# Cross attention with turned scores, maxima subtracted in PSUM, division behind the values; split key projections in self attention

**Profile.** One profiled execution on the slowest core, in us unless ns is written; L12 is line 12 of the kernel. 1 busy time (PEld: TensorE's weight loads), 2 busy tenths in 40 slices (PEclk: granted clock), 3 DMA queues, 4 the chain that ended last, 5 costly groups with the idle time before them and its releaser, 6 DMA issues.

```text
span 213.7 us, 4477 instructions; the slowest of 8 cores (211.3 to 213.7 us)
## 1 busy us (share of the span) xinstructions
PE 198.4 (93%) x1464; PEld 153.1 (72%) x1464; DVE 157.0 (73%) x404; ACT 135.8 (64%) x409; POOL 122.8 (57%) x214
## 2 busy tenths in 40 slices
PE   8998999999999999999999999699977999999884
PEld 8876377756776688787878778487655586878773
DVE  2189667997889437977646888636979849799995
ACT  2100435756457766888678799976898766765660
POOL 0356636784569437755754796658799738016500
PEclk9999999999999999999999999889999599999999
DMA  5875951583023295100000084000000000000002
GB/s 143 196 251 150 221 139 48 134 237 89 0 64 87 50 298 125 49 5 0 0 3 0 2 246 153 3 2 0 0 3 0 3 2 0 0 3 2 0 3 98
DMA packets 13063, 15.01 MB, mean 70 GB/s; under 512 B 2672, under 2 KB 9584, under 8 KB 13040
## 3 DMA queue, kind: packets, MB, share of 16 engines
q1 hardware_dynamic: 12848, 14.46, 24.7%
q10 hardware_dynamic: 192, 0.26, 0.5%
HBM read 10.00 MB, written 0.52 MB: 49 GB/s over the span
## 4 chain that ended last, share of the span: by engine, by line
PE 65%; DVE 19%; ACT 9%; issue 3%; POOL 1%; DVEq 0%; ACTq 0%; POOLq 0%
PE out_bank L633 6%; PE pair L633 5%; PE turned L682 5%; PE score L668 4%; PE y L698 4%; PE turned L1274 4%; ACT x_prob L1046 3%; PE out_bank L602 3%; PE turned L756 3%; DVE f_act_out L1745 2%; DVE x_nmax L1133 2%; PE y L1290 2%; PE out_bank L604 2%; PE out_bank L603 2%; PE pair L668 2%
## 5 line engine op out<-in xcount | busy, mean ns | idle before, releaser
L949 POOL TENSOR_SCALAR x_prob<-x_prob,x_rden 128x256 f32<-128x256 f32 x64 | 31.8, 510 | 16.6 <-DVE x_rden L1138 16.6
L373 POOL TENSOR_TENSOR s_rotated<-s_straight,s_crossed 128x512 f32<-128x512 f32 x16 | 20.4, 1276 | 18.1 <-DVE s_crossed L517 18.0
L381 POOL TENSOR_SCALAR s_prob<-s_prob,s_rden 128x128 f32<-128x128 f32 x32 | 18.5, 578 | 17.7 <-DVE s_rden L552 17.6
L1274 PE MATMUL turned<-ident,x_prob 128*128 128x128 f32 x128 | 21.7, 298 | 3.5 <-POOL x_prob L949 1.9
L1046 ACT ACTIVATE x_prob<-score,x_nmax 128x256 f32<-128x256 f32 x44 | 20.9, 489 | 4.7 <-DVE x_nmax L1133 4.7
L441 ACT ACTIVATE s_prob<-score,s_nmax 128x128 f32<-128x128 f32 x21 | 7.9, 375 | 21.9 <-DVE s_nmax L546 21.9
L1274 PEld LDWEIGHTS turned<-ident,x_prob 128*128 128x128 f32 x128 | 14.4, 148 | 10.2 <-POOL x_prob L949 5.0
L546 DVE TENSOR_REDUCE s_nmax<-score 128x1 f32<-128x128 f32 (+1 forms) x42 | 12.9, 348 | 6.9 <-PE score L671 6.8
L633 PE MATMUL out_bank<-s_xt,s_wqk 128*128 128x256 f32 x64 | 15.7, 387 | 0.7 <-ACT s_xt L422 0.3
L1133 DVE TENSOR_REDUCE x_nmax<-score 128x2 f32<-128x512 f32 x22 | 14.9, 678 | 1.6 <-PE pair L1258 1.6
L633 PE MATMUL pair<-s_xt,s_wqk 128*128 128x256 f32 x64 | 15.3, 381 | 0.6 <-DVE s_crossed L517 0.6
(11 more groups left out here) (229 smaller groups left out, 640.5 us busy)
## 6 DMA issues: line engine op xcount, KB each, us to landing
s_kq<-s_rotated SPq DMA_DIRECT2D x60, 64.0 KB, 2.1
s_wqk<-a_w_qk SPq DMA_DIRECT2D x8, 256.0 KB, 6.9
f_w_in<-f_w SPq DMA_DIRECT2D x2, 1024.0 KB, 7.7
s_wv<-a_w_v SPq DMA_DIRECT2D x2, 512.0 KB, 7.8
x<-x SPq DMA_DIRECT2D x2, 256.0 KB, 5.5
x<-a_w_o SPq DMA_DIRECT2D x1, 512.0 KB, 4.4
s_stage<-a_w_o SPq DMA_DIRECT2D x1, 512.0 KB, 5.3
x_prob<-c_w_k SPq DMA_DIRECT2D x1, 512.0 KB, 3.8
```

Source lines behind the costliest of these rows:

```text
L373: nc.gpsimd.tensor_tensor(rotated[:, g % 2, :, n % 2, :], straight[:, n % 2, :, :], crossed[:, n % 2, :, :], ALU.add).then_inc(rotated_don ...
L381: nc.gpsimd.tensor_scalar(pr[:, 0:P], pr[:, 0:P], rden[:, h % 4, 0:1], 1.0, ALU.mult, ALU.mult)
L949: last = nc.gpsimd.tensor_scalar(pr, pr, rden[:, h % 4, q:q + 1], 1.0, ALU.mult, ALU.mult)
L1274: last = nc.tensor.transpose(t_bank[h % 2][:, T * k + P * q:T * k + P * q + P], prob[:, h % 4, T * q + P * k:T * q + P * k + P], ident[:, :])
```

**Starting point.**

| | before |
|---|---|
| median of three runs | 215.6 us (215.31 to 215.63) |
| profiled execution, its own time | 215.7 us |
| its span (slowest core; all cores 211.3 to 213.7) | 213.7 us |
| TensorE matmuls busy | 198.4 us (93%) |
| VectorE busy | 157.0 us (73%) |
| ScalarE busy | 135.8 us (64%) |
| GpSimd busy | 122.8 us (57%) |
| granted TensorE clock, eight cores | 0.976 to 1.0 |
| first pair of cross-attention scores starts | 107.22 us |
| last pair of cross-attention scores starts | 172.23 us |
| last sum of cross attention (x2) starts | 184.78 us |

**Computes.**

```python
x = x + self_attention(layernorm(x))     # causal, 16 heads of 64, rope; 256 tokens, width 256
x = x + cross_attention(layernorm(x), ctx)   # 16 heads of 16, 256 keys, no mask:
    # Q, K, V = proj(query), proj(ctx), proj(ctx)
    # attn = softmax(einsum('bhqd,bhkd->bhqk', Q, K) / sqrt(16))
    # out = einsum('bhqk,bhkd->bhqd', attn, V) -> [b, s, 256] @ Wo.T + bo
x = x + feed_forward(layernorm(x))       # quantised, 256 -> 1024, conv of 3, silu, 1024 -> 256
```

**Change tried.** In self attention the query and key weights of projections 3 to 7 are split into halves (ScalarE makes `hi`, VectorE or GpSimd `lo`), and the second batch's projections 3 to 7 are made of three `f32r` products. `xt` of the second batch is split earlier. In cross attention scores are computed twice: once as before from the `hi` half of the queries alone, for the row maxima, and once turned, with keys on the partitions, in the same PSUM bank. The negated maxima are added to the turned scores by a product of the broadcast maxima with the identity. One activation makes the exponentials of a head straight into `prob_t`. `v_tok` is filled with ones beside the values, so the values' product gives the row sums too; its result is copied out, transposed, divided by the sums on VectorE, and transposed back. The output projection works on two chunks of 128 rows in place of four half-empty ones. Score banks are five in rotation in place of three and two for transposes. Parts of the feed-forward weights' sums move by some steps.

```diff
+    SPLIT, ON_VECTOR = 3, (3, 4)
+            if b == 1 and n >= SPLIT:                       # project_qk
+                pe.wait_ge(xt_lo_done, 1)
...
+                _, hi, lo = qk_part(n)
+                for half in range(2):
+                    at = slice(P * half, P * half + P)
+                    for k in range(KT):
+                        last = three(bank[:, T * half:T * half + T], (hi[:, k, at], lo[:, k, at]),
+                                     (xt_hi[:, k, :], xt_lo[:, k, :]), k == 0, k == KT - 1)
...
-    T_LAG, C_LAG, V_LAG = 3, 4, 5
+    V_LAG, Z_LAG, BACK_LAG, LO_LAG, O_LAG = 6, 7, 8, 9, 10
+    def bank_of(b, h):
+        i = 16 * b + h
+        return three_banks[i % 3] if i < 6 else five_banks[(i - 6) % 5]
...
-        def normalise(b, h):                                # gpsimd
-            for q in range(TT):
-                pr = prob[:, h % 4, T * q:T * q + T]
-                last = nc.gpsimd.tensor_scalar(pr, pr, rden[:, h % 4, q:q + 1], 1.0, ALU.mult, ALU.mult)
...
-                nc.scalar.copy(prob_t[:, t_slot(b, h), :], t_bank[h % 2][:, :]).then_inc(done.sem, 1)
...
-                    last = nc.scalar.activation(prob[:, t % 4, at], s_bank(b, t)[:, at], ACT.Exp,
-                                                bias=nmax[:, t % 4, q:q + 1],
-                                                accum_out=den[:, t % 4, q:q + 1])
+                nc.scalar.activation(prob_t[:, slot(b, t), :], bank_of(b, t)[:, :],
+                                     ACT.Exp).then_inc(exp_done.sem, 1)
...
+        def copy_y(g):                                      # scalar
+            nc.scalar.copy(y_sb[:, :], y_bank[:, 0:T]).then_inc(y_copied.sem, 1)
...
+        def maxima(b, h):                                   # vector
+            for n in (h, h + 1):
+                dve.wait_ge(max_ready.sem, max_ready.after(b, n + 1))
+                nc.vector.tensor_reduce(nmax[:, n % 4, :], bank_of(b, n)[:, :].rearrange("p (n k) -> p n k", k=T),
+                                        axis=AX.X, op=ALU.max, negate=True).then_inc(nmax_done.sem, 1)
+        def normalise(g):
+            nc.vector.reciprocal(rden[:, :, :], z[:, :, :, 16]).then_inc(rden_done.sem, 1)
...
+            nc.vector.tensor_tensor(yn[:, :, at:at + 64].rearrange("p t (n c) -> p t n c", c=16), z[:, :, :, 0:16],
+                                    rden[:, :, :].unsqueeze(3).to_broadcast([P, TT, 4, 16]),
+                                    ALU.mult).then_inc(yn_done.sem, 1)
...
+        def scores_for_maxima(b, h):                        # tensor
+                for g, r, bank in heads_of_two(b, h):
+                    last = mm(bank[:, at], q_hi[r, g, tok], k_mix[r, g, :], start=(q == 0), stop=(q == TT - 1))
...
+        def turned_scores(b, h):
+            pe.wait_ge(nmax_done.sem, nmax_done.after(b, h + 2))
...
+            for k in range(TT):
+                keys, at = slice(P * k, P * k + P), slice(T * k, T * k + T)
+                for g, r, bank in two:
+                    mm(bank[:, at], k_mix[r, g, keys], q_hi[r, g, :], start=(k == 0), stop=False)
+                for g, r, bank in two:
+                    mm(bank[:, at], k_mix[r, g, keys], q_lo[r, g, :], start=False, stop=False)
+            for n, (_, _, bank) in zip((h, h + 1), two):
+                for q in range(TT):
+                    last = mm(bank[:, :].rearrange("p (k q) -> p k q", q=T)[:, :, P * q:P * q + P],
+                              nmax[:, n % 4, q:q + 1].to_broadcast([P, P]),
+                              ident_r[:, :].unsqueeze(1).to_broadcast([P, TT, P]), start=False, stop=(q == TT - 1))
...
-        def transposes(b, h, first):
-            for q in range(TT):
-                for k in range(TT):
-                    last = nc.tensor.transpose(t_bank[h % 2][:, T * k + P * q:T * k + P * q + P],
-                                               prob[:, h % 4, T * q + P * k:T * q + P * k + P], ident[:, :])
...
+        def turn_y(g):
+            for t in range(TT):
+                last = nc.tensor.transpose(y_bank[:, T + P * t:T + P * t + P], y_sb[:, P * t:P * t + P], ident[:, :])
+        def turn_back(c):
+            for t in range(TT):
+                last = nc.tensor.transpose(y_bank[:, P * t:P * t + P], yn[:, t, :], ident[:, :])
...
+                if t % 2 and t < 15:                        # step of TensorE
+                    turned_scores(b, t + 1)
+                    if t < 13 and not (first and t < 5):
+                        scores_for_maxima(b, t + 3)
+                if more and t == 13:
+                    scores_for_maxima(b + 1, 0)
+                if more and t == 15:
+                    turned_scores(b + 1, 0)
+                    scores_for_maxima(b + 1, 2)
```

More of the change, by code:

```diff
@@ L407, in step @@
                         add_products(of, n)
+            if live and first and t in (1, 8, 9):
+                split_qk({1: 5, 8: 6, 9: 7}[t])
             if live and t == 14:
@@ L456, in step @@
                 weights.split_hi(nc, act, t - WO_HI)
-            if live and first and t == 4:
-                split_xt()
+            if live and first and t in (1, 2):
+                split_qk(5 + t)
             if live and first and 5 <= t < 7:
@@ L482, in start @@
             move(nc.scalar, 0, 0, range(2, NJ))
+            for n in range(SPLIT, 6):
+                split_qk(n)
         return start, step
@@ L570, in step @@
                 weights.split_lo(nc.vector, t - WO_LO)
-            if live and first and t == 8:
-                split_xt()
+            if live and first and t == 1:
+                for n in ON_VECTOR:
+                    split_qk(n)
             if live and first and 8 <= t < 10:
@@ L578, in step, with split_qk @@
                         rotate(of, n)
+            if live and first and t == 4:
+                split_xt()
+        def split_qk(n):
+            whole, hi, lo = qk_part(n)
+            dve.wait_ge(qk_hi_done, n - SPLIT + 1)
+            nc.vector.tensor_tensor(lo, whole, hi.bitcast(f32), ALU.subtract).then_inc(qk_lo_vector_done, 1)
         def start():
@@ L829, in cross_attention @@
     v_tok = sb("v_tok", [P, TT, H, SLOT])
-    yt = [sb("yt_hi", [P, NG, T], f32r), sb("yt_lo", [P, NG, T], f32r)]
-    pj, t_bank, y_bank, o_bank = core.pair[0], core.turned, core.y, core.out
-    score_banks = [core.score[0], core.pair[1], core.score[1]]
+    yt = [sb("yt_hi", [P, CHUNKS, T], f32r), sb("yt_lo", [P, CHUNKS, T], f32r)]
+    pj, y_bank, o_bank = core.pair[0], core.y, core.out
+    three_banks = [core.score[1], core.score[0], core.pair[1]]
+    five_banks = core.turned + three_banks
     consts_loaded = sem("consts_loaded")
@@ L893, in flat, with slot, user_before, group_at @@
         return ap.rearrange("p a b -> p (a b)")
[L895 to L899, removed]
+    def slot(b, h):
+        return (16 * b + h) % SLOTS
+    def bank_of(b, h):
+        i = 16 * b + h
+        return three_banks[i % 3] if i < 6 else five_banks[(i - 6) % 5]
+    def user_before(b, h):
+        i = 16 * b + h
+        return i - 3 if i < 6 else i - 5
+    def group_at(b, t, lag):
+        g = 4 * b + (t - lag) // 4
+        return g if (t - lag) % 4 == 0 and g >= 0 else None
+    def chunk_at(b, t, lag):
+        g = group_at(b, t, lag)
+        return g // 2 if g is not None and g % 2 else None
     def wait_for_weights_memory(eng):
@@ L1075, in start, with drain @@
                 wait_for_weights_memory(act)
-            weights.split_hi(nc, act, n)
-        return start, step
+            weights.split_hi(nc, act, n, loads=8 if n == 3 else 1)
+        def drain(t):
+            if t == 0:
+                copy_y(4 * B - 1)
+            if t == 2:
+                split_y(CHUNKS * B - 1)
+        return start, step, drain
     def vector(dve):
@@ L1130, in step, with rest_of_y @@
+        def rest_of_y(c):
+            dve.wait_ge(y_hi_done.sem, c + 1)
+            n = c % CHUNKS
+            nc.vector.scalar_tensor_tensor(yt[1][:, n, :], y_bank[:, 0:T], bias_v[:, n:n + 1],
+                                           yt[0][:, n, :].bitcast(f32), ALU.add,
+                                           ALU.subtract).then_inc(y_lo_done.sem, 1)
         def step(b, t, first, live, more):
+            if b < 0 and t == 15:
+                maxima(0, 0)
             if live:
-                dve.wait_ge(s_ready.sem, s_ready.after(b, t + 1))
@@ L1140, in step @@
-            if not copied_by_scalar(b, h) and (h < 0 and not first or h >= 0 and live):
-                dve.wait_ge(t_ready.sem, t_ready.after(b, h + 1))
-                nc.vector.tensor_copy(prob_t[:, t_slot(b, h), :], t_bank[0][:, :]).then_inc(pt_even_done.sem, 1)
+                h = t + 2
+                if first and t < 6:
+                    if t % 2:
+                        maxima(b, t + 1)
+                elif t % 2 == 0 and h < 16:
+                    maxima(b, h)
+            if live and more and t == 14:
+                maxima(b + 1, 0)
@@ L1143, in step @@
```

(128 more changed lines are left out.)

247 lines of the change are left out of this document (132 added, 115 removed).

**Effect.** Run time went up by 4.7%.

| | before | after |
|---|---|---|
| median | 215.62 us | 226.04 us (225.22 to 226.72) |
| ratio to before | | 1.047, 95% interval 1.041 to 1.053 |
| profiled execution, its own time | 215.7 us | 225.2 us |
| spans of the eight cores | 211.3 to 213.7 us | 221.0 to 223.4 us |
| granted TensorE clock of the cores | 0.976 to 1.0 | 0.946 to 0.954 |

A forecast was written before the change was run, and what follows sets the result against it. TensorE was taken to bound the 20 to 60 us stretch, and a new maxima loop the cross-attention pairs. Savings of 2 (projections), 5 (pairs) and 2 us (drain) gave 207 us, range 202.5 to 213.5 us.

The forecast's parts named there:

- should both mostly go: Cross attention: TensorE's idle 3.1 of 15 us at 150 to 165 us and its 0.66 clock at 165 to 175 us mostly vanish.
- 5 us from a shorter run of pairs: Cross attention, first to last pair: periods of about 3.7 and 3.4 us plus 7 us self attention, 60 against 65 us.
- The other side: Cross-attention loop: waits open TensorE gaps before most pairs, the clock falls, periods reach 4.3 us, giving 217 us; slower 0.09.
- The projections: Second batch's query and key projections, 20 to 60 us: five split, each 1.44 us against 1.89 us, about 2 us saved.
- hardly falls: TensorE's cross-attention work: 19 us of transposes and half the output products go; 17 us plus 4 us of turning y come.
- The loop's floor of 3.2 us a pair: Cross attention: turned scores need both maxima, whose products follow the previous pair's turned scores; at least 3.2 us per pair.
- a shorter drain: Behind the last pair of cross attention: the drain, 12.5 us to x2, should lose some 2 us.

**Why the prediction was wrong.**

**The main cause.** The change puts waits of 1.0 to 2.2 us for the row maxima in front of TensorE, and within them or about 2 us behind them its clock is granted at half, 1.2 in place of 2.4 GHz: 10 to 12 us of full clock lost on each core, against 0 to 5 us before. With 65 products of zeros laid into the waits and nothing else changed the kernel took 217.2 us in place of 226.0 us, with all cores at the full clock. So the halved clock costs the changed kernel 8.8 us (8.5 us by the ratios 1.047 and 1.0076 to the kernel before, each beside its own runs of it). Some of that the kernel before pays too: of its cores the one at the full clock ends at 211.3 us, the slowest at 213.7 us. Core against core at the full clock the change costs 3.9 us (215.2 against 211.3 us), which leaves some 6.5 of the 10.4 us to the clock, an estimate.

**The step that failed.** The prediction said that the idle time of TensorE between 150 and 165 us and the clock of 0.66 behind it "should both mostly go", because VectorE, ScalarE and GpSimd are relieved. They were relieved (VectorE from 13.3 to 9.5 us in that stretch, ScalarE from 13.6 to 7.9 us), and idle time in it fell from 3.1 to 1.0 us. But the clock was not freed by that. It fell in all cores at 156 to 160 us, about 2 us behind a wait for the maxima of 1.0 us, and again at 164 to 168 us, within one of 2.2 us, and then stayed at half until 180 to 184 us though matmul records filled most of that time. A forecast of the clock has to ask for single waits and what will wait there, not for the mean load of the engines. The Trainium skill, page "TensorE: Matmul & The Clock Gate", section "What's actually happening", says that the throttled state is the default and that activity releases it, with only two levels. The traces agree on the two levels (0.50 and 1.00 in windows that lie wholly inside one). They agree with the release only in part: from 175 to 185 us the engine's records fill 10.00 of 10.00 us on the slowest core at a mean clock of 0.56, and the half clock ended only at 183.9 us.

**The second step that failed: 5 us from a shorter run of pairs.** The prediction set 60 us from the first to the last pair of cross-attention scores against 65 us before. The 65 us are those of a core whose clock was halved twice in that stretch; on a core of the same kernel at the full clock it is 61.5 us. With the clock kept full the new pairs take 62.6 us, so 1.0 us more in place of 5 us less. And the first pair starts 3.3 us later behind self attention, as its maxima have to be there first; the sum had nothing for that.

**The other side was named, at too low a price and chance.** The sentence on the strongest way to a slower kernel had the very mechanism: gaps in front of most pairs, and the clock falling in them. It gave the two together 217 us and the chance of slower 0.09. That is too little for the clock, since a halved clock of 20 us was not taken from the rows, where the kernel before already showed a stretch at 0.66. The kernel reached 217.2 us only with its clock kept full, so that the two numbers are near is luck. The measured 226.0 us lies outside the range of 202.5 to 213.5 us.

**The projections: right in kind, mis-sized.** Five of eight projections as three products each were to save 2 us. With that part alone the kernel took 214.1 us, and the stretch of self attention fell from 80.90 to 79.41 us, so 1.5 us. The forecast set 1.89 us, the length of a record with its latency, against 1.44 us, a distance from start to start. From start to the next start the old projection takes 1.73 or 1.92 us and the new one 1.52 or 1.63 us.

**TensorE's work in cross attention "hardly falls": near in sum, wrong in its terms.** At the full clock TensorE is busy 70.25 us from the last masked scores of self attention to the last sum of cross attention with the old cross attention, and 78.92 us with the new one and 65 zero products. At 0.12 us each (the pitch of 256 columns) those make 7.8 us, an estimate, which leaves 71.1 us, 0.9 us more. Besides, six of the 48 records of the feed-forward convolution's products have moved out of the stretch, some 1.4 us at 0.23 us each. The misses have both signs. A group of four transposes takes 0.41 us up to a full-height product behind it and 0.59 us up to scores or values, so 13 to 19 us for 32 heads, where the forecast took 19. The identity products have 256 columns, not 512, and cost 0.67 us a pair, 10.7 us for 16 pairs, not 14. The products for the maxima cost 0.43 us a pair (151.47 to 151.90 us), not 0.23.

**The loop's floor of 3.2 us a pair and a shorter drain: the floor holds, the periods and the drain do not.** With the clock kept full a pair takes 3.2 to 5.7 us. The first batch's take 4.3 us on average (110.15 to 140.06 us for seven) against 3.7 us forecast, the second batch's 3.9 us (145.41 to 172.73 us for seven) against 3.4 us. The loop's cost stands as waits: TensorE's idle time plus zero products make 11.8 us from the last masked scores to the last sum (4.0 + 7.8), against 8.25 us with the old cross attention (78.50 - 70.25). That is 3.6 us more, and with 0.9 us of work it makes the 4.4 us by which the stretch is longer. The stretch behind cross attention takes 0.9 us more as well (28.9 to 29.9 us): all 48 records of the convolution's products lie in it, where six of them lay ahead of the last sum. The drain, the steps behind the last pair, was to lose 2 us; at the full clock it takes 12.6 us as before, and 15.1 us in the changed kernel as it stands (176.03 to 191.13 us), with the clock halved for its first 5.6 us.

**The sum.** Against 215.6 us: 1.5 us less for the projections (214.1 us with them alone), 3.1 us more for the new cross attention at the full clock (217.2 us), 8.8 us more for the clock (226.0 us). The 3.1 us understate the new cross attention at the full clock, which costs 5.3 us by the two stretches (4.4 and 0.9 us): with the projections alone six of eight cores still lose about 3.4 us of full clock, and the slowest core sets the time.

**What stays open.** Filling waits with full-height products of zeros held the clock; whether it is the idle time, or too little work on the array around it (scores use 32 of 128 rows), was not told apart. Nor was why a wait of 1.4 us is followed by the halved clock on three of eight cores and not on the others. The order that would take the waits away was not found: with the maxima's products moved ahead of the turned scores, the kernel took 229.9 us.

**What to carry to other kernels.**

Taking load off engines that are not the bottleneck gained nothing here by itself. When a change puts a new two-engine loop in front of TensorE (a result that it must have back before its next product), look for the single waits of a microsecond or two that come with it, and take the price of the clock behind them from the rows before, not only that of the wait. A length read from a core whose clock was halved is no baseline for a forecast at the full clock: read it on a core that kept the clock. A quick test is to lay products of zeros into the waits: if the kernel with more work is faster, the clock was the cost, and here 65 of them gained 8.8 us.

**What the hardware showed that was not expected.**

- Waits as short as 1.0 and 2.2 us stood in front of halved stretches of 3 and 17 us on all eight cores, and the longer of these did not end while TensorE's records filled 10.00 of 10.00 us.
- The same wait does not always bring the fall: 1.38 us at 114 to 116 us stood on all eight cores, and three of them fell. From 185 to 193 us TensorE was busy for 3.84 of 8.00 us on the slowest core, with waits of 1.1 and 1.3 us, at the full clock.
- Adding work made the kernel faster: 226.0 us, 220.9 us with 34 zero products, 217.2 us with 65, and the spread of the runs fell from 1.5 to 0.3 us between the first and the last of these.
- Four products of 256 columns that follow row-tiled products of 32 rows take 0.67 us from the first start on, where a run of such products has 0.12 us each (0.48 us).
